# Layer 1's q projection: high and low part of the weights in the two halves of one stationary tile

## The chip, the core and the metric

The kernel runs on one core of a Trainium2 chip. The metric is device time in microseconds (us); the median of 3 runs of the kernel before is 2990.43 us (2990.22 to 2991.2).

## The reference

The input `x` has 8 images of 512 channels and 32 x 32 = 1024 pixels, in float32. Two layers follow one another on every image. Layer 0 is a group norm, an attention with 8 heads of 64 channels, a projection and a residual. Layer 1 is what the change touches:

```python
xf = x.reshape(b, c, n)
q = jnp.einsum('dc,bcn->bnd', Wq, xf) + bq
k = jnp.einsum('dc,bcn->bdn', Wq, xf) + bq[:, None]
energy = jnp.einsum('bnd,bdm->bnm', q, k)
attention = jax.nn.softmax(energy, axis=-1)
v = jnp.einsum('ec,bcn->ben', Wv, xf) + bv[:, None]
out = jnp.einsum('bcj,bij->bci', v, attention)
out = gamma[0] * out.reshape(b, c, h, w) + x
```

`Wq` has 64 rows, and q and k are the same numbers, so the kernel computes them once and calls them g.

## The kernel before, in words

**Precision by parts.** TensorE (PE) reads fp32r operands. Every float32 factor is therefore kept as a high part (the value rounded to fp32r) and a low part (value minus high part), and a product of two factors is three matmuls: high x high, high x low, low x high (`product`, L1086 to L1091). ScalarE (ACT) makes the high part by a copy with rounding, VectorE (DVE) the low part by a subtraction; this runs after every product whose result is a factor of the next.

**Order.** The images come one after another. In each, layer 0's heads run first, then the output projection adds to `x_mid`, the image between the layers. `x_mid` is split into `xh` and `xl` by `mid_hi_part` on ACT (L690) and `mid_lo_part` on DVE (L968), four channel tiles (k) of 128 channels for each half of 512 pixels (n). Then comes layer 1, in an order written out by hand in `LAYER1` (L44), which PE, ACT and DVE all follow: g of half 0, tile 0 of v, g of half 1, tile 1 of v, first half of tile 2 of v, the first pair of score matmuls for the row maxima ("max" 0), second half of tile 2, "max" 1, and so on. Each engine takes its own instructions strictly in its own order. The order on SP's queue (DMAs) is also fixed.

**The stage around the change.** For each half n:

- PE, `project_g` (L1291): for each of the four channel tiles a `product`, 12 matmuls of 128 x 128 by 512 columns, into one 512-column half of the PSUM bank `misc` ("m0" for n = 0, "m1" for n = 1). The 64 columns of the weights stand twice side by side in the 128, so that the 64 rows of g come out twice, in rows 0 to 63 and 64 to 127.
- ACT, `split_g` (L702): three copies with the bias from PSUM, by L705: all 128 rows to `q_hh[0]` (the high part, twice), rows 0 to 63 to `k_h1[0]` and to `k_hl[0]`. The last one counts up `g_hi`.
- DVE, `lo_g` (L986): two subtractions by L989, rows 0 to 63 to `q_lm[0]`, rows 64 to 127 to the lower half of `k_hl[0]`; the second one signals that the PSUM half is drained.

ACT then has `split_v` (L599) for the v tile that PE made meanwhile, DVE has `split_v_lo` (L825), which frees that tile's bank (`s0` or `s1`): PE needs bank `s0` again for tile 2 of v. `max_part` (L1122) of layer 1's tile 0 makes two matmuls (L1140), one for each half of the keys: the first waits until g of half 0 is drained, the second until g of half 1 is drained. DVE takes the row maxima (L849, L847).

**Weights.** High and low parts of all weights are made once at the start and written to DRAM; for Wq that is `wq1_high` and `wq1_raw` (after POOL's subtraction the low part), written by SP at L391 to `qk_hl[HEADS]`. `load_wqk` (L395) brings them into `w_qk[0]` in every image, in head 4's turn. `hf` is a work tile of 128 x 1024.

Of the kernel before, what the change touches and what calls it, by code (L numbers as in the profile page):

```python
# [8 lines left out]
P = 128  # L9
KT = C // P  # L10
# [3 lines left out]
HEADS = 8  # L14
D = C // HEADS
HALF = 512
NH = N // HALF
# [4 lines left out]
F32 = mybir.dt.float32  # L22
F32R = mybir.dt.float32r
ALU = mybir.AluOpType
ACT = mybir.ActivationFunctionType
# [3 lines left out]
MISC = ("m0", "m1")  # L29
# [85 lines left out]
def place(what):  # L115

    kind = what[0]
    if kind in ("v", "v1"):
        return S[what[1] % 2]
    if kind == "s":  # L120
        return S[what[2] % 2]
    if kind == "qk":
        return MISC[what[2]] if what[1] < 2 else "m0"
    if kind == "g":
        return MISC[what[1]]
    return {"pv": "acc", "proj": "m0", "den": "s1"}.get(kind) or OUT_PAIRS[what[1]]
# [46 lines left out]
def pair_of(what):  # L173
    return next(pair for pair in USES if what in USES[pair])
# [24 lines left out]
def attention_kernel(nc, x, wqk, wv, wv1, wp, wq1, pb, norm_w, norm_b, bv1, bq1, gamma, group, ident, out):  # L199
    with ExitStack() as ctx:  # L200
        def sb(name, shape, dt=F32):
            return ctx.enter_context(nc.sbuf_tensor(name, shape, dt))

        def sem(name):
            return ctx.enter_context(nc.semaphore(name))

        qk_hl = nc.dram_tensor("qk_hl", [HEADS + 1, P, 2, KT * P], F32, kind="Internal").ap()
# [21 lines left out]
        xh = sb("xh", [P, KT, N], F32R)  # L229
        xl = sb("xl", [P, KT, N], F32R)  # L230
        w_p_0 = sb("w_p", [P, 2, C], F32R)
        w_p_2 = sb("w_p2", [P, 2, C], F32R)
        w_qk = [sb(f"w_qk{i}", [P, 2, KT, P], F32R) for i in range(2)]
        k_hl = [sb(f"k_hl{i}", [P, N], F32R)[:] for i in range(2)]
        q_hh = [sb(f"q_hh{i}", [P, N], F32R)[:] for i in range(2)]
        q_lm = [sb(f"q_lm{i}", [P, N], F32R)[:] for i in range(2)]
        k_h1 = [sb(f"k_h1{i}", [P, N], F32R) for i in range(2)]
        eh = [sb(f"eh{i}", [P, N], F32R) for i in range(2)]
        el = [sb(f"el{i}", [P, N], F32R) for i in range(2)]
        hf = sb("hf", [P, N])  # L240
# [9 lines left out]
        bq_c, gamma_c = scal[:, 0:1], scal[:, 1:2]  # L250
# [11 lines left out]
        wqk_out, wv_out, w2_out = sem("wqk_out"), sem("wv_out"), sem("w2_out")  # L262
# [9 lines left out]
        wqk_loaded = [sem(f"wqk_loaded{i}") for i in range(2)]  # L272
# [7 lines left out]
        )  # L280
        t1_filled, t1_drained = sem("t1_filled"), sem("t1_drained")
        residual, o_scaled = sem("residual"), sem("o_scaled")
        out_ready, out_done, dve_step = sem("out_ready"), sem("out_done"), sem("dve_step")

        def half(n):
            return slice(n * HALF, (n + 1) * HALF)

        def rows_of(h):
            return slice(D * (h % 2), D * (h % 2) + D)

        def misc(pair):

            return bank["misc"][:, half(MISC.index(pair))]
# [58 lines left out]
        def _(sp):  # L352
# [26 lines left out]
            for i in range(KT):  # L379
                sp.wait_ge(w2_split, i + 1)  # L380
                for part, tile in enumerate((w2_high[i].bitcast(F32), w2_raw[i])):
                    if i < KT // 2:
                        dst = v1_hl[:, part, i * N : (i + 1) * N]
                    else:
                        t = NH * (i - KT // 2)
                        dst = p_hl[t : t + NH, :, part, :].rearrange("t p n -> p t n")
                        tile = tile.rearrange("p (t n) -> p t n", t=NH)
                    sp.dma_start(dst, tile).then_inc(w2_out, 16)
            sp.wait_ge(w2_split, KT + 1)
            for part, tile in enumerate((wq1_high.bitcast(F32), wq1_raw)):  # L390
                sp.dma_start(qk_hl[HEADS, :, part, :], tile).then_inc(w2_out, 16)  # L391
            sp.wait_ge(w_split, KT + 1)
            sp.dma_start(v_hl.rearrange("p a (k n) -> p a k n", k=KT), w_v[:].bitcast(F32)).then_inc(wv_out, 16)

            def load_wqk(h):  # L395
                i = h % 2
                sp.dma_start(w_qk[i][:].bitcast(F32), qk_hl[h].rearrange("p a (k n) -> p a k n", k=KT)).then_inc(
                    wqk_loaded[i], 16
                )

            def load_wp(p):
                sp.dma_start(w_p[p].bitcast(F32), p_hl[p]).then_inc(wp_loaded, 16)
# [38 lines left out]
            def prologue(im):  # L441
                wait_filled(im, ("qk", 0, 1))
                load_wqk(2)
                twin(im, 0)
                wait_filled(im, ("qk", 1, 1))
                load_wqk(3)
                twin(im, 1)
                for n in range(NH):
                    max_row(im, 0, n)
# [14 lines left out]
            def image(b, image_x, image_out, next_x):  # L464
                for h in range(HEADS):
                    if h:
                        spread_denominators(b, h - 1)
                        return_inverses(b, h - 1)
                    if h < LAST:
                        for n in range(NH):  # L470
                            max_row(b, h + 1, n)
                    if h + 4 <= HEADS:
                        wait_filled(b, ("qk", h + 2, 1))
                        load_wqk(h + 4)
                    if h == 5 and next_x is not None:
                        wait_filled(b, ("qk", LAST, 1))
                        load_wqk(1)
                    if h + 2 < HEADS:
                        twin(b, h + 2)
                    if h == 1:  # L480
                        sp.wait_ge(out_done, 16 + b * NH * 16)
                        sp.dma_start(x_mid[:], image_x).then_inc(mid_loaded, 16)
                    if h == 2:
                        wait_filled(b, ("v", ST - 1))
                        load_wp(1)
                    if h == LAST:
                        wait_filled(b, ("s", LAST - 1, ST - 1))
                        load_wp(3)
                        wait_filled(b, LAST_PROJECT)
                        load_wv1(0)  # L490
                        sp.wait_ge(wp1_read, b + 1)
                        load_wv1(1)
# [84 lines left out]
        def _(act):  # L577
# [11 lines left out]
            def wait_filled(im, what, pair=None):  # L589
                act.wait_ge(filled[pair or pair_of(what)], filling(im, what, pair))  # L590
# [58 lines left out]
            def image(b, last):  # L649
# [18 lines left out]
                for h in range(HEADS):  # L668
                    for j in range(ST):
                        i = h * ST + j  # L670
# [30 lines left out]

                def split_g(n):  # L702
                    wait_filled(b, ("g", n))
                    for dst, r in ((q_hh[0], slice(0, P)), (k_h1[0], slice(0, D)), (k_hl[0], slice(0, D))):
                        last_part = nc.scalar.activation(  # L705
                            dst[r, half(n)], misc(MISC[n])[r, :], ACT.Identity, bias=bq_c[r, :]
                        )
                    last_part.then_inc(g_hi, 1)

                def exp1_high(i):  # L710
# [41 lines left out]
        def _(dve):  # L752
# [61 lines left out]
            def drain(ins, what, pair=None):  # L814
                ins.then_inc(drained[pair or pair_of(what)], 1)
# [69 lines left out]
            def image(b, last):  # L885
# [92 lines left out]
                r, c = rows_of(LAST), PIECES[-1]  # L978
# [5 lines left out]
                        mid_lo_part(m, n)  # L984

                def lo_g(n):  # L986
                    dve.wait_ge(g_hi, b * NH + n + 1)
                    for dst, r in ((q_lm[0], slice(0, D)), (k_hl[0], slice(D, P))):
                        low = nc.vector.scalar_tensor_tensor(  # L989
                            out=dst[r, half(n)], in0=misc(MISC[n])[r, :], scalar=bq_c[r, :],  # L990
                            in1=q_hh[0][r, half(n)].bitcast(F32), op0=ALU.add, op1=ALU.subtract,
                        )
                    drain(low, ("g", n))

                for what in LAYER1:
                    if what[0] == "g":
# [68 lines left out]
        def _(pe):  # L1065
# [11 lines left out]
            def wait_free(im, what, pair=None):  # L1077
                pe.wait_ge(drained[pair or pair_of(what)], use(im, what, pair))
# [4 lines left out]
            def fill(ins, what, pair=None):  # L1083
                ins.then_inc(filled[pair or pair_of(what)], 1)

            def product(ps, weights, moving, start, stop):  # L1086

                (w_high, w_low), (m_high, m_low) = weights, moving
                nc.tensor.matmul(ps, w_high, m_high, start=start, stop=False)  # L1089
                nc.tensor.matmul(ps, w_high, m_low, start=False, stop=False)  # L1090
                return nc.tensor.matmul(ps, w_low, m_high, start=False, stop=stop)  # L1091
# [96 lines left out]
            def image(b, last_image):  # L1188
# [72 lines left out]
                for h in range(HEADS):  # L1261
                    for j in range(ST):
                        i = h * ST + j
# [27 lines left out]
                def project_g(n):  # L1291
                    what = ("g", n)
                    if n == 0:
                        pe.wait_ge(wqk_loaded[0], 16 * (b * (HEADS // 2 + 1) + HEADS // 2 + 2))
                    wait_free(b, what)
                    w = w_qk[0]
                    for k in range(KT):
                        pe.wait_ge(mid_lo, b * NH * KT + n * KT + k + 1)
                        last = product(
                            misc(place(what)), (w[:, 0, k, :], w[:, 1, k, :]), (xh[:, k, half(n)], xl[:, k, half(n)]),  # L1300
                            k == 0, k == KT - 1,
                        )
                    fill(last, what)

                def scores1(i):
# [57 lines left out]
                for n in range(NH):  # L1363
                    for j in range(ST):
                        i = n * ST + j
# [63 lines left out]
```

## Time and profile before

| | |
|---|---|
| median of 3 runs | 2990.43 us |
| the profiled execution's own time | 2990.27 us |
| its span, first to last instruction | 2988.5 us |
| PE busy | 2929.6 us, 98% of the span, 12384 matmuls |
| DVE busy | 2122.8 us, 71% |
| ACT busy | 1730.4 us, 58% |
| POOL busy | 416.8 us, 14% |

A share of busy time is a mean over the span. A matmul's recorded duration is longer than the distance to the next one's start, because matmuls overlap in the array; the distance between starts is what a stretch of matmuls costs. The same holds, less strongly, for ACT and DVE, whose next instruction can start a little before the end of the last.

### The profile page before, as it was taken

How to read it: one execution, taken by the hardware profiler on the slowest of the kernel's cores; microseconds unless marked ns; L12 is line 12 of the kernel's file. 1: busy time of each engine (PE TensorE's matmuls, PEld its weight loads, DVE VectorE, ACT ScalarE, POOL GpSimd, SP SyncE). 2: the span in 40 equal slices, each digit the busy share in tenths (PEclk: the TensorE clock that was granted, in tenths of full speed). 3: DMA queues.
4: the chain of work that ended last, by engine and by line, in shares of the span. 5: the costliest groups of instructions: out<-in, count | busy, mean ns of one | idle time of the engine just before them, and what ended most of it. 6: DMA issues, size and time to landing. Idle time of an engine off the chain costs nothing.

```text
span 2988.5 us, 32824 instructions
## 1 busy us (share of the span) xinstructions
PE 2929.6 (98%) x12384; PEld 2377.6 (80%) x12384; DVE 2122.8 (71%) x2910; ACT 1730.4 (58%) x2163; POOL 416.8 (14%) x253
## 2 busy tenths in 40 slices
PE   5999999999999999999999999999999999999998
PEld 4888888878888788888888878888888888888886
DVE  5777667776677766777667776777757777577773
ACT  3777437764377643776447764477545765457653
POOL 2012011120111101111101111011110111101111
PEclk9999999999999999999999999999999999999999
DMA  8111211112121111212112121121211212112110
GB/s 298 59 47 50 71 50 58 46 50 71 50 75 33 54 64 50 75 33 81 36 54 71 43 78 40 49 68 40 78 43 46 70 39 76 43 50 75 26 39 29
DMA packets 88284, 179.96 MB, mean 60 GB/s; under 512 B 42560, under 2 KB 42816, under 8 KB 84672
## 3 DMA queue, kind: packets, MB, share of 16 engines
q1 hardware_dynamic: 88128, 177.88, 18.5%
q8 instruction: 98, 1.61, 0.2%
q14 instruction: 58, 0.48, 0.1%
HBM read 131.47 MB, written 28.02 MB: 53 GB/s over the span
## 4 chain that ended last, share of the span: by engine, by line
PE 92%; DVE 4%; issue 2%; ACT 1%; DMA 1%; POOL 0%; SPq 0%; POOLq 0%; DVEq 0%; ACTq 0%
PE ps_s L1146 9%; PE ps_s L1147 9%; PE ps_misc L1140 8%; PE ps_acc L1197 7%; PE ps_acc L1198 7%; PE ps_acc L1208 7%; PE ps_misc L1089 6%; PE ps_misc L1091 6%; PE ps_misc L1090 5%; PE ps_s L1090 4%; PE ps_s L1089 4%; PE ps_s L1091 4%; DVE el L896 2%; PE ps_misc L1342 2%; PE ps_misc L1343 2%; PE ps_misc L1358 2%
## 5 line engine op out<-in xcount | busy, mean ns | idle before, releaser
L614 ACT ACTIVATE eh<-ps_s 128x1024 fp32r<-128x1024 f32 (+1 forms) x640 | 601.3, 939 | 658.0 <-PE ps_s L1147 656.3
L896 DVE TENSOR_TENSOR el<-ps_s,eh 128x1024 fp32r<-128x1024 f32 (+1 forms) x640 | 710.9, 1111 | 258.2 <-PE ps_acc L1358 154.3
L849 DVE TENSOR_REDUCE mx_half<-ps_misc 128x1 f32<-128x512 f32 x960 | 653.8, 686 | 297.4 <-PE ps_misc L1140 287.7
L617 ACT ACTIVATE ps_s<-ps_s 128x1024 f32<-128x1024 f32 (+1 forms) x640 | 597.6, 934 | 0.0
L1197 PE MATMUL ps_acc<-eh,vh 128*128 128x512 f32 x1024 | 404.8, 395 | 2.8 <-ACT hf L653 1.5
L1198 PE MATMUL ps_acc<-eh,vl 128*128 128x512 f32 x1024 | 403.7, 394 | 0.0
L1146 PE MATMUL ps_s<-q_hh,k_hl 128*128 128x512 f32 x896 | 359.2, 401 | 3.0
L1147 PE MATMUL ps_s<-q_lm,k_h 65*128 65x512 f32 x896 | 355.0, 396 | 0.0
L1208 PE MATMUL ps_acc<-el,vh 128*128 128x512 f32 x1024 | 309.0, 392 | 0.2
L1140 PE MATMUL ps_misc<-k_hl,q_hh 128*128 128x512 f32 x704 | 286.6, 420 | 1.4 <-DVE mx_half L849 1.4
L1140 PEld LDWEIGHTS ps_misc<-k_hl,q_hh 128*128 128x128 f32 x704 | 213.3, 309 | 52.8 <-issue 21.9
L599 ACT ACTIVATE vh<-ps_s 128x512 fp32r<-128x512 f32 x128 | 76.5, 598 | 285.2 <-PE ps_s L1091 285.2
L1089 PE MATMUL ps_misc<-xh,w_qk 128*128 128x512 f32 x576 | 228.1, 396 | 11.1 <-DVE xl L806 9.4
L1208 PEld LDWEIGHTS ps_acc<-el,vh 128*128 128x128 f32 x1024 | 191.6, 188 | 47.1 <-DVE el L896 2.6
L1198 PEld LDWEIGHTS ps_acc<-eh,vl 128*128 128x128 f32 x1024 | 192.9, 188 | 44.7
L1091 PE MATMUL ps_misc<-xh,w_qk 128*128 128x512 f32 x576 | 228.1, 396 | 0.0
L1090 PE MATMUL ps_misc<-xl,w_qk 128*128 128x512 f32 x576 | 226.0, 392 | 0.0
L1197 PEld LDWEIGHTS ps_acc<-eh,vh 128*128 128x128 f32 x1024 | 194.4, 190 | 33.8 <-ACT hf L653 4.9
L1146 PEld LDWEIGHTS ps_s<-q_hh,k_hl 128*128 128x128 f32 x896 | 170.2, 190 | 42.1 <-DVE el L896 12.3
L1090 PE MATMUL ps_s<-w_v,xh 128*128 128x512 f32 x512 | 200.4, 391 | 0.0
L1089 PE MATMUL ps_s<-w_v,xh 128*128 128x512 f32 x512 | 200.2, 391 | 0.0
L1091 PE MATMUL ps_s<-w_v,xl 128*128 128x512 f32 x512 | 199.8, 390 | 0.0
(159 smaller groups left out, 4670.5 us busy)
## 6 DMA issues: line engine op xcount, KB each, us to landing
w_qk<-qk_hl SPq DMA_DIRECT2D x70, 512.0 KB, 3.5
w_v<-v_hl SPq DMA_DIRECT2D x22, 1024.0 KB, 6.6
x_in<-in_x SPq DMA_DIRECT2D x8, 2048.0 KB, 7.8
x_mid<-in_x SPq DMA_DIRECT2D x8, 2048.0 KB, 8.7
out<-x_mid SPq DMA_DIRECT2D x16, 1024.0 KB, 4.4
k_h<-k_hl SPq DMA_DIRECT2D x48, 256.0 KB, 3.0
x_r<-rden_row SPq DMA_DIRECT2D x32, 256.0 KB, 3.4
w_v<-v_hl SPq DMA_DIRECT2D x16, 512.0 KB, 5.4
```

What stands on the lines that cost most here:

```text
L614: nc.scalar.activation(eh[i % 2][:, 0:width], src, ACT.Exp, scale=scale).then_inc(e_hi, 1)
L849: drain(nc.vector.reduce_max(mx_half[h % 2][:, t, n : n + 1], misc(pair), AX_X), what)
L896: nc.vector.tensor_tensor(el[i % 2][:, 0:width], src, eh[i % 2][:, 0:width].bitcast(F32), ALU.subtract).then_inc(emptied, 1)
L1089: nc.tensor.matmul(ps, w_high, m_high, start=start, stop=False)
L1090: nc.tensor.matmul(ps, w_high, m_low, start=False, stop=False)
L1091: return nc.tensor.matmul(ps, w_low, m_high, start=False, stop=stop)
L1140: last = nc.tensor.matmul(ps, q_hh[s][:, queries], k_hl[s][:, half(n)], start=True, stop=True)
L1146: nc.tensor.matmul(ps, k_hl[s][:, keys], q_hh[s][:, half(n)], start=True, stop=False)
L1147: return nc.tensor.matmul(ps, k_h1[h % 2][0 : D + 1, keys], q_lm[s][0 : D + 1, half(n)], start=False, stop=True)
L1197: nc.tensor.matmul(bank["acc"][:, half(n)], head_v(vh, h, key), moving, start=key == 0, stop=False)
L1198: last = nc.tensor.matmul(bank["acc"][:, half(n)], head_v(vl, h, key), moving, start=False, stop=False)
L1208: last = nc.tensor.matmul(bank["acc"][:, half(n)], head_v(vh, h, key), el[i % 2][:, half(a)], start=False, stop=key == ST - 1,)
```

## The change

The stationary tile of 128 columns for layer 1's g now holds the high part of the 64 weight columns in columns 0 to 63 and their low part in columns 64 to 127. PE multiplies it by `xh` and by `xl` of each channel tile: two matmuls in place of three, 8 for each half in place of 12. Rows 0 to 63 of the PSUM half then hold (high weights) x g's input, rows 64 to 127 (low weights) x g's input, and g is the sum of the two halves and the bias.

To add them, ACT first copies rows 64 to 127 to rows 0 to 63 of `hf` (signal `g_low`), DVE adds the upper rows and the bias to that in place (signal `g_sum`), ACT makes four copies of the sum with rounding, 64 rows each (two for `q_hh[0]`, `k_hl[0]`, `k_h1[0]`; signal `g_hi`), and DVE makes the two subtractions from the sum and signals the drained PSUM half as before. SP writes the two halves of the tile at the start with two strided DMAs, and loads only this one tile for layer 1 in each image.

```diff
--- before.py
+++ after.py
@@ -280,6 +280,7 @@
         )
         t1_filled, t1_drained = sem("t1_filled"), sem("t1_drained")
         residual, o_scaled = sem("residual"), sem("o_scaled")
+        g_low, g_sum = sem("g_low"), sem("g_sum")
         out_ready, out_done, dve_step = sem("out_ready"), sem("out_done"), sem("dve_step")
 
         def half(n):
@@ -388,15 +389,20 @@
                     sp.dma_start(dst, tile).then_inc(w2_out, 16)
             sp.wait_ge(w2_split, KT + 1)
             for part, tile in enumerate((wq1_high.bitcast(F32), wq1_raw)):
-                sp.dma_start(qk_hl[HEADS, :, part, :], tile).then_inc(w2_out, 16)
+
+                rows = slice(part * D, part * D + D)
+                sp.dma_start(
+                    qk_hl[HEADS, :, 0, :].rearrange("p (k n) -> p k n", k=KT)[:, :, rows],
+                    tile.rearrange("p (k n) -> p k n", k=KT)[:, :, rows],
+                ).then_inc(w2_out, 16)
             sp.wait_ge(w_split, KT + 1)
             sp.dma_start(v_hl.rearrange("p a (k n) -> p a k n", k=KT), w_v[:].bitcast(F32)).then_inc(wv_out, 16)
 
             def load_wqk(h):
-                i = h % 2
-                sp.dma_start(w_qk[i][:].bitcast(F32), qk_hl[h].rearrange("p a (k n) -> p a k n", k=KT)).then_inc(
-                    wqk_loaded[i], 16
-                )
+                i, parts = h % 2, slice(0, 1 if h == HEADS else 2)
+                sp.dma_start(
+                    w_qk[i][:, parts].bitcast(F32), qk_hl[h].rearrange("p a (k n) -> p a k n", k=KT)[:, parts]
+                ).then_inc(wqk_loaded[i], 16)
 
             def load_wp(p):
                 sp.dma_start(w_p[p].bitcast(F32), p_hl[p]).then_inc(wp_loaded, 16)
@@ -701,10 +707,10 @@
 
                 def split_g(n):
                     wait_filled(b, ("g", n))
-                    for dst, r in ((q_hh[0], slice(0, P)), (k_h1[0], slice(0, D)), (k_hl[0], slice(0, D))):
-                        last_part = nc.scalar.activation(
-                            dst[r, half(n)], misc(MISC[n])[r, :], ACT.Identity, bias=bq_c[r, :]
-                        )
+                    nc.scalar.activation(hf[0:D, half(n)], misc(MISC[n])[D:P, :], ACT.Copy).then_inc(g_low, 1)
+                    act.wait_ge(g_sum, b * NH + n + 1)
+                    for dst in (q_hh[0][0:D, half(n)], q_hh[0][D:P, half(n)], k_hl[0][0:D, half(n)], k_h1[0][0:D, half(n)]):
+                        last_part = nc.scalar.activation(dst, hf[0:D, half(n)], ACT.Copy)
                     last_part.then_inc(g_hi, 1)
 
                 def exp1_high(i):
@@ -984,13 +990,15 @@
                         mid_lo_part(m, n)
 
                 def lo_g(n):
+                    dve.wait_ge(g_low, b * NH + n + 1)
+                    g = hf[0:D, half(n)]
+                    nc.vector.scalar_tensor_tensor(
+                        out=g, in0=misc(MISC[n])[0:D, :], scalar=bq_c[0:D, :], in1=g, op0=ALU.add, op1=ALU.add
+                    ).then_inc(g_sum, 1)
                     dve.wait_ge(g_hi, b * NH + n + 1)
-                    for dst, r in ((q_lm[0], slice(0, D)), (k_hl[0], slice(D, P))):
-                        low = nc.vector.scalar_tensor_tensor(
-                            out=dst[r, half(n)], in0=misc(MISC[n])[r, :], scalar=bq_c[r, :],
-                            in1=q_hh[0][r, half(n)].bitcast(F32), op0=ALU.add, op1=ALU.subtract,
-                        )
-                    drain(low, ("g", n))
+                    high = q_hh[0][0:D, half(n)].bitcast(F32)
+                    nc.vector.tensor_tensor(q_lm[0][0:D, half(n)], g, high, ALU.subtract)
+                    drain(nc.vector.tensor_tensor(k_hl[0][D:P, half(n)], g, high, ALU.subtract), ("g", n))
 
                 for what in LAYER1:
                     if what[0] == "g":
@@ -1296,10 +1304,12 @@
                     w = w_qk[0]
                     for k in range(KT):
                         pe.wait_ge(mid_lo, b * NH * KT + n * KT + k + 1)
-                        last = product(
-                            misc(place(what)), (w[:, 0, k, :], w[:, 1, k, :]), (xh[:, k, half(n)], xl[:, k, half(n)]),
-                            k == 0, k == KT - 1,
-                        )
+
+                        for x_part in (xh, xl):
+                            last = nc.tensor.matmul(
+                                misc(place(what)), w[:, 0, k, :], x_part[:, k, half(n)],
+                                start=k == 0 and x_part is xh, stop=k == KT - 1 and x_part is xl,
+                            )
                     fill(last, what)
 
                 def scores1(i):
```

## Rows read from the trace of the kernel before

**Rows 1.** The page, part 1: busy time, share of the span, instructions.

```profile
PE 2929.6 (98%) x12384; PEld 2377.6 (80%) x12384; DVE 2122.8 (71%) x2910; ACT 1730.4 (58%) x2163; POOL 416.8 (14%) x253
```

**Rows 2.** Who waited for whom, PE: total us, times, longest us.

```profile
PE ps_misc L1089 <- DVE xl L806: 9.4, 1, 9.4
...
PE ps_acc L1140 <- DVE mx_half L847: 1.7, 7, 0.2
```

**Rows 3.** Timeline of PE, first image's q stage: start us, us, what, [idle before].

```profile
310.03 0.47 PE L1089 MATMUL ps_misc<-xh,w_qk 128*128 128x512 f32 x1 [0.20 <-issue]
...
310.34 0.40 PE L1090 MATMUL ps_misc<-xl,w_qk 128*128 128x512 f32 x1
...
315.57 0.39 PE L1089 MATMUL ps_misc<-xh,w_qk 128*128 128x512 f32 x1
...
322.38 0.63 PE L1140 MATMUL ps_misc<-k_hl,q_hh 128*128 128x512 f32 x2
...
322.84 0.39 PE L1089 MATMUL ps_s<-w_v,xh 128*128 128x512 f32 x1
...
334.35 0.85 PE L1140 MATMUL ps_acc<-k_hl,q_hh 128*128 128x512 f32 x2 [0.24 <-DVE mx_half L847]
...
335.04 0.39 PE L1089 MATMUL ps_s<-w_v,xh 128*128 128x512 f32 x1
```

**Rows 4.** Timeline of ACT, same stage.

```profile
309.96 2.49 ACT L690 ACTIVATE xh<-x_mid 128x512 fp32r<-128x512 f32 x4 [2.43 <-DVE x_mid L959]
...
313.05 0.69 ACT L705 ACTIVATE q_hh<-ps_misc,scal 128x512 fp32r<-128x512 f32 x1 [0.60 <-PE ps_misc L1091]
...
313.64 0.67 ACT L705 ACTIVATE k_h<-ps_misc,scal 64x512 fp32r<-64x512 f32 x1
```

**Rows 5.** Timeline of DVE, same stage.

```profile
311.70 2.49 DVE L968 TENSOR_TENSOR xl<-x_mid,xh 128x512 fp32r<-128x512 f32 x4
...
314.91 0.74 DVE L989 SCALAR_TENSOR_TENSOR q_lm<-ps_misc,scal,q_hh 64x512 fp32r<-64x512 f32 x1 [0.72 <-ACT k_hl L705]
...
315.67 0.76 DVE L989 SCALAR_TENSOR_TENSOR k_hl<-ps_misc,scal,q_hh 64x512 fp32r<-64x512 f32 x1
...
316.46 0.69 DVE L825 TENSOR_TENSOR vl<-ps_s,vh 128x512 fp32r<-128x512 f32 x1
...
321.11 0.76 DVE L989 SCALAR_TENSOR_TENSOR k_hl<-ps_misc,scal,q_hh 64x512 fp32r<-64x512 f32 x1
...
322.81 1.29 DVE L849 TENSOR_REDUCE mx_half<-ps_misc 128x1 f32<-128x512 f32 x2 [0.23 <-PE ps_misc L1140]
```

**Rows 6.** Timeline of DVE and PE, same stage of the fifth image, one line each.

```profile
1792.41 0.76 DVE L989 SCALAR_TENSOR_TENSOR k_hl<-ps_misc,scal,q_hh 64x512 fp32r<-64x512 f32 x1
...
1793.67 0.63 PE L1140 MATMUL ps_misc<-k_hl,q_hh 128*128 128x512 f32 x2
```

**Rows 7.** Timeline of ACT in the prologue of the first image.

```profile
51.95 0.59 ACT L604 ACTIVATE k_hl<-ps_misc 64x512 fp32r<-64x512 f32 x1 [2.62 <-PE ps_misc L1091]
...
52.57 0.59 ACT L605 ACTIVATE q_hh<-ps_misc 64x512 fp32r<-64x512 f32 x1
...
53.19 0.63 ACT L610 ACTIVATE q_hh<-q_hh 64x512 fp32r<-64x512 f32 x1
...
75.12 1.03 ACT L614 ACTIVATE eh<-ps_s 128x1024 fp32r<-128x1024 f32 x1 [0.94 <-PE ps_s L1147]
```

**Rows 8.** Timeline of PE, its first full-size matmuls.

```profile
33.52 0.63 PE L1090 MATMUL ps_misc<-xl,w_qk 128*128 128x512 f32 x1
...
36.92 0.40 PE L1089 MATMUL ps_misc<-xh,w_qk 128*128 128x512 f32 x1
```

**Rows 9.** Timeline of SP's queue in the prologue.

```profile
45.68 2.48 SPq L391 DMA_DIRECT2D qk_hl<-hf  x2
```

**Rows 10.** DMA issues by line: KB each, median us from issue to landing.

```profile
qk_hl<-hf SPq DMA_DIRECT2D x2, 256.0 KB, 4.1
```

## The prediction, made before the changed kernel ran

> **What bounds the kernel now.** I read the page's busy times first: PE is busy 98% of the span, DVE 71%, ACT 58% [rows 1]. Then the view of who waited for whom, for PE alone: after the start (9.4 us before its first full-size matmul) its longest kind of wait is 1.7 us in 7 times [rows 2]. So PE runs without a break, and whatever is taken from its work or added to its waiting after the start goes into the time at full price. Then the timelines of the three engines over the stage that is changed, in the first image. On PE the stage is a stream: from 310.34 to 315.57 are 23 starts, 0.2274 us each [rows 3]. But the cover is thin. DVE's last subtraction for g of half 1 ends at 321.11 + 0.76 = 321.87 [rows 5], and the score matmul that needs half 0 starts at 322.38, the one that needs half 1 0.23 later [rows 3]. PE arrives about 0.7 us after its data. In the fifth image the subtraction ends at 1793.17 and the matmuls start at 1793.67, again 0.50 later [rows 6]; I take all 8 images as equal and reckon one.
>
> **What it removes.** 4 matmuls for each half: 4 x 0.2274 = 0.91 us, 1.82 us an image, 14.6 us in all, if PE never waits.
>
> **What it adds: a longer way from g's last matmul to its drained bank.** Before: ACT, then DVE. After: ACT, DVE, ACT, DVE, and both wait inside it, in order, so that the v tile's split behind them waits too. Prices:
> - Signal and start: from the start of the last matmul to the start of the engine waiting for it 0.43 us (322.38 to 322.81) [rows 3, 5]; between ACT and DVE 0.03 after the end (DVE's 316.46 after 315.67 + 0.76; ACT's 53.19 after 52.57 + 0.59) [rows 5, 7]; to PE I take twice that, 0.06, as an estimate.
> - ACT's copy of 64 rows from PSUM 0.59, from SBUF 0.63 (L604, L610) [rows 7]. DVE's sum 0.74 (L989); its subtractions 0.69, like L968, of which four take 2.49, thus start 0.60 apart [rows 5].
> - Neighbours overlap by 0.1 us where all operands start at partition 0 (ACT 313.05 to 313.64 for a duration of 0.69 [rows 4]). They don't where one starts at 64: L604 reads rows 64 to 127 and its successor starts 0.62 later for 0.59 [rows 7]; the L989 that writes rows 64 to 127 is followed after 0.79 for 0.76 [rows 5]. The first copy, the second of the four (to `q_hh[0]` rows 64 to 127) and the second subtraction are such. So four copies take 0.66 + 0.66 + 0.53 + 0.63 = 2.48 us from first start to last end, and the two subtractions start 0.72 apart.
>
> The Trainium skill (ScalarE: Activation LUTs, What ACT_TABLE_LOAD costs) says that back-to-back ACTIVATEs overlap by about 93 ns, without exception. [Rows 4] agree, [rows 7] do not; by the page's rule the four copies would be 0.25 us shorter in each half and the sum below 1.29 us an image, time 3000.6 us.
>
> **The sum, first image.** PE starts g of half 0 at 310.03 as now; the eighth matmul starts at 310.34 + 6 x 0.2274 = 311.70, and its result is there for ACT at 312.13. ACT still has `mid_hi_part` until 309.96 + 2.49 = 312.45 [rows 4], so its first copy runs 312.47 to 313.06. DVE is in `mid_lo_part` (from 311.70, four times [rows 5]) and can start the sum at 314.10: to 314.84. Copies 314.87 to 317.35. Subtractions 317.38, and 318.10 to 318.79: half 0 drained. DVE's split of v tile 0 comes only now, 318.82 to 319.51 (ACT's part of it, from 317.25, is not last). PE meanwhile: v tile 0 from 311.93, g of half 1 from 314.66 (its last `xl` is there at 314.19), v tile 1 from 316.48, and at 319.21 it wants bank `s0` for tile 2, which it gets at 319.57: a wait of 0.36 that now doesn't exist. With 0.08 more for the restart (310.03 to 310.34 is 0.31, not 0.23) and 6 matmuls it is at the score matmul for half 0 at 321.0, for half 1 at 321.25.
>
> Half 1: ACT comes to its first copy after the v split, at 317.25 + 0.62 = 317.87, ends 318.46. DVE comes after its v split, 318.82 + 0.60 = 319.42: sum to 320.16. Copies 320.19 to 322.67. Subtractions 322.70, and 323.42 to 324.11. PE gets half 1 at 324.17, **2.9 us after it wanted it**. A score matmul that starts from a wait costs more: the pair at 334.35, which has waited, is followed by the next at 0.69, the pair at 322.38 at 0.46 [rows 3]; so a single one 0.46. Tile 2's second half then starts at 324.63, where it now starts at 322.84: **1.79 us later an image**, 14.3 us over 8. What is late next is nothing new: DVE's maxima, which now start at 322.81 [rows 5], follow the v tile 1 split at 324.14 to 324.83 and so stay in the same place behind PE; later waits (the 0.24 at 334.35) hang on PE's own results and move with it. There is no later idle time on PE to take the delay up.
>
> The profiled execution took 2990.27 us, 0.16 below the median; 2990.27 + 14.3 = **3004.6 us**.
>
> Edits at nothing: SP's two strided writes of the tile at the start begin at 45.68, take 4.1 us to land [rows 9, 10], and the first consumer behind them, ACT's first exponent, runs at 75.12 [rows 7]; smaller pieces may take several times as long and stay hidden. The halved load of this tile in head 4's turn has three heads of time. PE's two matmuls on one tile still load it twice; that work lies in the wait anyway.
>
> **Bounds.** Below: if every neighbour overlapped by 0.1 us, the chain would end 0.9 us earlier: 0.91 us an image, 2997.6. Above: no overlap anywhere, double hand-offs, copies at 0.69 like L705's [rows 4]: about 1.0 us more an image, 3012.6. I keep 1.79, as every pair is taken from a row with the same starting partitions.
>
> **Rivals.**
> - *PE's clock falls in the wait.* At the start, after 9.4 us of idleness, starts are (36.92 - 33.52) / 8 = 0.425 us apart [rows 8], 512 columns at 1.2 GHz, then 0.2274, the pace of 2.4 GHz. If the new wait did the same, 8 matmuls of 0.20 more are 1.58 us an image: 14.3 + 12.7, 3017.3 us. Against: the wait is 2.9 us, not 9.4; nothing in the trace lies between. The Trainium skill (TensorE: Matmul & The Clock Gate, Why this matters for your kernels) warns of the lower clock after idle gaps between bursts; no row here shows it for a gap of this length. Chance 0.10.
> - *The chain is covered, faster.* PE needs the last subtraction by 321.19, not 324.11. The copies decide: eight of them lie on the chain; at under 0.26 us instead of 0.53 to 0.66, PE never waits: 2990.27 - 14.6 = 2975.7. Every copy row of 512 columns speaks against it. Chance 0.05.
> - *Half of it.* Chain shorter by over 1.0 us, through overlaps and cheaper subtractions that no row shows: within 6 us of now, 2993. Chance 0.07.
>
> **Numbers.** My forecast has 0.78, its own range 2997.6 to 3012.6; the range given is the same, and leaves the clock and the fast cases out. 0.2% (6.0 us) is about what a measurement can tell from no change. Slower 0.87 (forecast and clock, less a little for its low end), same 0.08, faster 0.05.
>
> **What would show it.** PE with 64 matmuls fewer, its busy time down by some 14.6 us, but idle up by about twice that; two new waits of PE in each image, about 0.3 us at tile 2 of v for DVE's L825 and about 2.7 us at the second score matmul of tile 0 for the second subtraction; in that stage four ACT copies over 2.48 us; starts still 0.23 apart after the wait. A wait of under 1 us there, or copies that take half, would prove the sum wrong; starts 0.43 apart after it would prove the clock rival.

## The result, and the profile after

| | before | after |
|---|---|---|
| median of 4 runs | 2990.32 us (2989.62 to 2991.2) | 3012.62 us (3012.15 to 3013.39) |
| ratio | | 1.0074, 95% interval 1.0062 to 1.0087 |
| the profiled execution | 2990.27 us | 3013.39 us |
| its span | 2988.5 us | 3011.6 us |
| mean granted clock of PE over the span | 0.998 | 0.994 |

The changed kernel is 22.3 us slower. The page, part 1, beside [rows 1]:

```profile
PE 2930.6 (97%) x12320; PEld 2374.1 (79%) x12320; DVE 2129.8 (71%) x2926; ACT 1749.3 (58%) x2195; POOL 417.1 (14%) x253
```

PE has its 64 matmuls less, but its busy time has not fallen by 14.6 us: it is 1.0 us above that of before. Matmuls that are left must have become longer. The view of who waited for whom, for PE (line, total us, times, longest us), beside [rows 2]:

```profile
PE ps_misc L1148 <- DVE k_hl L1001: 21.9, 8, 2.7
...
PE ps_acc L1148 <- DVE mx_half L853: 1.9, 8, 0.2
```

The first of these is new: 8 times 2.73 us, once an image, the second score matmul of tile 0 (L1148 is the old L1140) waiting for DVE's second subtraction. The timeline of PE in the first image's stage (start us, duration us, what, [idle before]), beside [rows 3]; the stage starts here 0.29 us later, at 310.32 instead of 310.03:

```profile
310.32 0.47 PE L1309 MATMUL ps_misc<-xh,w_qk 128*128 128x512 f32 x1 [0.20 <-issue]
...
319.28 0.39 PE L1099 MATMUL ps_s<-w_v,xl 128*128 128x512 f32 x1
319.80 0.50 PE L1097 MATMUL ps_s<-w_v,xh 128*128 128x512 f32 x1
...
321.30 0.40 PE L1148 MATMUL ps_misc<-k_hl,q_hh 128*128 128x512 f32 x1
324.43 0.78 PE L1148 MATMUL ps_misc<-k_hl,q_hh 128*128 128x512 f32 x1 [2.73 <-DVE k_hl L1001]
325.01 0.63 PE L1097 MATMUL ps_s<-w_v,xh 128*128 128x512 f32 x1
325.43 0.63 PE L1098 MATMUL ps_s<-w_v,xh 128*128 128x512 f32 x1
...
328.04 0.40 PE L1097 MATMUL ps_s<-w_v,xh 128*128 128x512 f32 x1
```

PE gets bank `s0` at 319.80 (0.23 us after the start at 319.28, as in the stream before it, would have been 319.51), reaches the score matmul of half 0 at 321.30, and that of half 1 at 324.43. **After** the wait the first two starts are 0.58 us apart and the next ones 0.42 to 0.43, until about 327.6; from 328.04 on it is 0.23 again. The view of busy time by stretch (from:to, length, busy of PE, PEld, DVE, ACT, POOL with counts, PE's granted clock, DMA share, GB/s) shows it as granted clock:

```profile
311.00:321.00 10.00, 9.87 (x44) 7.83 (x43) 6.84 (x11) 6.51 (x11) 0.00 (x0) 1.00 0.72 263
324.50:327.50 3.00, 3.00 (x7) 2.39 (x8) 1.70 (x3) 0.00 (x0) 0.00 (x0) 0.50 0.02 5
327.60:331.00 3.40, 3.40 (x16) 2.91 (x15) 2.60 (x4) 0.60 (x1) 0.00 (x0) 1.00 0.00 0
```

Half of full speed, 1.2 GHz, for the 3 us behind the wait; 2.4 GHz before it and after. The timeline of ACT, beside [rows 4]:

```profile
312.76 0.59 ACT L710 ACTIVATE hf<-ps_misc 64x512 f32<-64x512 f32 x1
315.17 1.27 ACT L713 ACTIVATE q_hh<-hf 64x512 fp32r<-64x512 f32 x2 [1.81 <-DVE hf L995]
316.45 0.63 ACT L713 ACTIVATE k_hl<-hf 64x512 fp32r<-64x512 f32 x1
316.99 0.61 ACT L713 ACTIVATE k_h<-hf 64x512 fp32r<-64x512 f32 x1
317.63 0.60 ACT L605 ACTIVATE vh<-ps_s 128x512 fp32r<-128x512 f32 x1
318.25 0.59 ACT L710 ACTIVATE hf<-ps_misc 64x512 f32<-64x512 f32 x1
```

And that of DVE, beside [rows 5]:

```profile
314.40 0.74 DVE L995 SCALAR_TENSOR_TENSOR hf<-ps_misc,scal,hf 64x512 f32<-64x512 f32 x1
317.64 0.68 DVE L1000 TENSOR_TENSOR q_lm<-hf,q_hh 64x512 fp32r<-64x512 f32 x1 [2.50 <-ACT k_h L713]
318.33 0.69 DVE L1001 TENSOR_TENSOR k_hl<-hf,q_hh 64x512 fp32r<-64x512 f32 x1
319.05 0.69 DVE L831 TENSOR_TENSOR vl<-ps_s,vh 128x512 fp32r<-128x512 f32 x1
319.66 0.73 DVE L995 SCALAR_TENSOR_TENSOR hf<-ps_misc,scal,hf 64x512 f32<-64x512 f32 x1
...
323.59 0.69 DVE L1001 TENSOR_TENSOR k_hl<-hf,q_hh 64x512 fp32r<-64x512 f32 x1
```

These are the sum's way: ACT's first copy, DVE's sum, ACT's four copies, DVE's two subtractions, the v split behind them, and then half 1 the same way. The engines idle between them for each other (DVE waits 2.50 us for the copies, twice an image).

How long the stage is can be read from the timelines of PE, from the first matmul of g of half 0 to the first of layer 1's attention, which is this one in the first image of the kernel before:

```profile
343.15 0.40 PE L1342 MATMUL ps_misc<-eh,vh 128*128 128x512 f32 x1
```

and this one after:

```profile
346.51 0.40 PE L1352 MATMUL ps_misc<-eh,vh 128*128 128x512 f32 x1
```

In the first image 33.12 us before (310.03 to 343.15) and 36.19 after (310.32 to 346.51). Over the 8 images it is 33.11 to 33.17 before; after it is 36.10 to 36.19 in images 1, 3, 5 and 7 and 36.39 to 36.43 in images 2, 4, 6 and 8. That is 25.1 us more in all. The span grew by 23.1: the stretches between the stages of images 1 and 2, and of 4 and 5, were 1.2 and 1.3 us longer in the kernel before, where PE waited for an exponential of ACT twice (1.3 us of idle time on its list, the row below; counted by starts, the wait in the first of these stretches and the slower restart behind it make up all 1.2 us). The changed kernel's list has no such row.

```profile
PE ps_acc L1197 <- ACT eh L614: 1.3, 2, 0.6
```

### The profile page after: what moved, and what is told of

Its sections match the earlier page's. It is cut to its first block, busy times and chain, and to the rows that moved or that the text cites. A ratio compares the mean times of both kernels' runs of the same rounds, so it can differ in the third digit from the quotient of the medians.

```text
span 3011.6 us, 32744 instructions
## 1 busy us (share of the span) xinstructions
PE 2930.6 (97%) x12320; PEld 2374.1 (79%) x12320; DVE 2129.8 (71%) x2926; ACT 1749.3 (58%) x2195; POOL 417.1 (14%) x253
## 4 chain that ended last, share of the span: by engine, by line
PE 84%; DVE 10%; ACT 3%; issue 2%; DMA 0%; SPq 0%; POOL 0%; POOLq 0%; DVEq 0%
PE ps_s L1154 9%; PE ps_s L1155 9%; PE ps_misc L1148 8%; PE ps_acc L1205 7%; PE ps_acc L1206 7%; PE ps_acc L1216 6%; PE ps_misc L1099 4%; PE ps_misc L1097 4%; PE ps_misc L1098 4%; PE ps_s L1098 3%; PE ps_s L1097 3%; PE ps_s L1099 3%; DVE el L902 3%; PE ps_misc L1352 2%; PE ps_misc L1353 2%; PE ps_acc L1368 2%
## 5 line engine op out<-in xcount | busy, mean ns | idle before, releaser
L1148 PE MATMUL ps_misc<-k_hl,q_hh 128*128 128x512 f32 x704 | 290.3, 423 | 23.3 <-DVE k_hl L1001 21.9
L1148 PEld LDWEIGHTS ps_misc<-k_hl,q_hh 128*128 128x128 f32 x704 | 213.9, 309 | 76.8 <-DVE k_hl L1001 24.1
L1097 PE MATMUL ps_misc<-xh,w_qk 128*128 128x512 f32 x512 | 202.7, 396 | 9.4 <-DVE xl L812 9.4
L1097 PE MATMUL ps_s<-w_v,xh 128*128 128x512 f32 x512 | 204.9, 400 | 1.1
L1098 PE MATMUL ps_s<-w_v,xh 128*128 128x512 f32 x512 | 204.1, 399 | 0.0
L1099 PE MATMUL ps_misc<-xh,w_qk 128*128 128x512 f32 x512 | 203.1, 397 | 0.0
L1098 PE MATMUL ps_misc<-xl,w_qk 128*128 128x512 f32 x512 | 200.9, 392 | 0.0
```

What stands on the lines that cost most here:

```text
L1148: last = nc.tensor.matmul(ps, q_hh[s][:, queries], k_hl[s][:, half(n)], start=True, stop=True)
```

## The experiments

The theory after the result: an image loses 1.7 us to data that come late and another 1.3 to 1.6 us to PE's lower clock behind the wait, while the 1.82 us of saved matmuls lie inside that wait. Rivals: the saved matmuls are not saved (the packed tile is slow); the 25 us are all late data, and the clock comes with them at no cost; the lower clock needs no long wait. Diffs are against the changed kernel; medians are of 4 to 10 runs, each beside runs of the kernel before on the same chip (its medians there: 2990.8, 2990.5 and 2991.1 us).

### The packed tile without its sum

```diff
-                    nc.scalar.activation(hf[0:D, half(n)], misc(MISC[n])[D:P, :], ACT.Copy).then_inc(g_low, 1)
-                    act.wait_ge(g_sum, b * NH + n + 1)
...
+                    for dst, r in ((q_hh[0], slice(0, P)), (k_h1[0], slice(0, D)), (k_hl[0], slice(0, D))):
...
-                    dve.wait_ge(g_low, b * NH + n + 1)
...
+                    for dst, r in ((q_lm[0], slice(0, D)), (k_hl[0], slice(D, P))):
...
```

> Leaves out the adding of the two halves of the rows (and with it the low weights' share of g): 8 matmuls a half as in the changed kernel, but ACT's three copies and DVE's two subtractions as in the kernel before. Theory (the packed tile saves its matmuls in full, and the loss comes from the sum's way alone): PE reaches the second score matmul of tile 0 about 0.7 us after its data, no wait there, clock 2.4 GHz throughout; 64 x 0.2274 us less, 2975.7 us. Rival (two matmuls from one tile in a row, or the packed tile, cost PE more than 0.2274 each): 2990 us or more.

Measured: 2974.25 us, ratio 0.9944 (0.9929 to 0.9959). The stage takes 31.30 to 31.34 us, 1.8 less than before. The timeline of PE, first image:

```profile
309.60 0.47 PE L1307 MATMUL ps_misc<-xh,w_qk 128*128 128x512 f32 x1 [0.20 <-issue]
...
320.13 0.63 PE L1146 MATMUL ps_misc<-k_hl,q_hh 128*128 128x512 f32 x2
```

The score pair at 320.13 waits for nothing, 10.53 us after the stage's start (before: 322.38 - 310.03 = 12.35). So the matmuls are saved in full, also with the same tile loaded twice in a row; what is lost, the sum's way loses.

### A third matmul put back

```diff
-                        for x_part in (xh, xl):
+                        for i, x_part in enumerate((xh, xl, xl)):
...
```

> The changed kernel with a third matmul on each channel tile (low part of x a second time, so g is not the reference's): PE has all its 64 matmuls back, the way of the sum is unchanged. Theory (the end is set by the sum's way, PE's saved work lies in the wait, and it is the long wait that brings the lower clock): the wait at the second score matmul falls from 2.73 us to 1.1 to 1.5, tile 0's score matmul comes at the same place against the stage's start, the clock stays at 2.4 GHz, 1.79 us an image over the kernel before: 3002 to 3005 us, 8 to 10 us faster than the changed kernel with 64 matmuls more. Rival A (PE's work is on the path): 3012.6 + 14.6 = 3027 us. Rival B (the clock falls after any wait of over 1 us): 3012 to 3015 us, starts 0.43 us apart after the wait.

Measured: 3003.86 us, ratio 1.0045 (1.003 to 1.006), mean clock 0.998. **64 matmuls more than the changed kernel, and 8.8 us faster.** Who waited for whom:

```profile
PE ps_misc L1148 <- DVE k_hl L1001: 10.9, 8, 1.4
```

PE's timeline, first image:

```profile
310.90 0.47 PE L1309 MATMUL ps_misc<-xh,w_qk 128*128 128x512 f32 x1 [0.21 <-issue]
...
325.01 0.60 PE L1148 MATMUL ps_misc<-k_hl,q_hh 128*128 128x512 f32 x1 [1.35 <-DVE k_hl L1001]
325.45 0.40 PE L1097 MATMUL ps_s<-w_v,xh 128*128 128x512 f32 x1
325.69 0.39 PE L1098 MATMUL ps_s<-w_v,xh 128*128 128x512 f32 x1
```

The second score matmul starts 14.11 us after the stage's start (310.90 to 325.01); in the changed kernel it is also 14.11 (310.32 to 324.43). So PE's work is not on the path there, the sum's way is. The wait is 1.33 to 1.36 us instead of 2.73, the first start behind it comes after 0.44 us (0.43 with the filled wait of the next section), the ones from then on are 0.23 apart, and the stage takes 34.83 to 34.86 us in every image: 1.72 more than before. Against 36.10 to 36.43, that is the sum's way without the clock.

### The wait filled

```diff
                     elif t == 0:
+                        if n:
+                            wait_free(im, ("max", HEADS, 1))
+                            for _ in range(11):
+                                nc.tensor.matmul(
+                                    bank["acc"][:, half(0)], xh[:, 0, 0:P], xh[:, 0, half(0)], start=True, stop=True
+                                )
                         wait_drained(im, ("g", n))
```

> The changed kernel with 11 matmuls of no use (into the free bank acc) between the two score matmuls of tile 0, where PE waits. Theory (as for the third matmul): 11 x 0.2274 = 2.5 us of the wait are filled, some 0.3 us of it are left, the data come at the same time, the clock stays at 2.4 GHz, and the time is that of the sum's way alone, 3002 to 3005 us. Rival (the whole 25 us are the late data, the lower clock costs nothing): 3012.6 us as the changed kernel.

Measured: 3003.17 us, ratio 1.0041 (1.0026 to 1.0056). The timeline of PE, first image:

```profile
320.90 2.69 PE L1145 MATMUL ps_acc<-xh 128*128 128x512 f32 x11
323.81 0.59 PE L1154 MATMUL ps_misc<-k_hl,q_hh 128*128 128x512 f32 x1 [0.21 <-DVE k_hl L1001]
324.24 0.39 PE L1097 MATMUL ps_s<-w_v,xh 128*128 128x512 f32 x1
```

The filler occupies PE from 320.90, 0.21 us of the wait are left, and the score matmul comes 14.11 us after the stage's start (309.70), as in the last two kernels. The stage is 34.83 to 34.84 us in all images. The data are as late as ever; only the clock has changed. The two experiments price it alike: 36.27 (mean of the changed kernel's 8 stages) - 34.84 = 1.43 us an image, 11.4 us in all, and the late data 34.84 - 33.13 = 1.71, 13.7 us.

### The first copy signalled at once

```diff
...
-                    for dst in (q_hh[0][0:D, half(n)], q_hh[0][D:P, half(n)], k_hl[0][0:D, half(n)], k_h1[0][0:D, half(n)]):
+                    nc.scalar.activation(q_hh[0][0:D, half(n)], hf[0:D, half(n)], ACT.Copy).then_inc(g_hi, 1)
+                    for dst in (q_hh[0][D:P, half(n)], k_hl[0][0:D, half(n)], k_h1[0][0:D, half(n)]):
                         last_part = nc.scalar.activation(dst, hf[0:D, half(n)], ACT.Copy)
-                    last_part.then_inc(g_hi, 1)
+                    last_part.then_inc(g_rest, 1)
...
                         wait_drained(im, ("g", n))
+                        pe.wait_ge(g_rest, im * NH + n + 1)
```

> The changed kernel with DVE's two subtractions released by the first of ACT's four copies (the only one that they read) instead of the fourth; PE waits for the other three by a semaphore of its own. Theory (what is late are ACT's copies and DVE's passes one after another): three copies, 1.85 us, leave the chain of each half; half 1 is complete at about 321.7 (the fourth copy's end) instead of 324.1 on the first image's scale, PE waits 0.5 to 1.0 us, clock 2.4 GHz: 0.4 to 1.0 us an image faster than the kernel before, 2982 to 2987 us. Rival (the late part is the added hand-offs and waiting order, not the copies): a wait of 2 us or more stays, 3000 us or more.

Measured: 2985.52 us, ratio 0.9982 (0.9973 to 0.9992): with the first copy signalled by itself, the change is faster than the kernel before. From the list of PE's waits:

```profile
PE ps_misc L1150 <- ACT k_h L714: 7.7, 8, 1.0
```

DVE's timeline, first image:

```profile
314.99 0.74 DVE L996 SCALAR_TENSOR_TENSOR hf<-ps_misc,scal,hf 64x512 f32<-64x512 f32 x1
316.43 0.68 DVE L1001 TENSOR_TENSOR q_lm<-hf,q_hh 64x512 fp32r<-64x512 f32 x1 [0.70 <-ACT q_hh L712]
...
320.93 0.68 DVE L1001 TENSOR_TENSOR q_lm<-hf,q_hh 64x512 fp32r<-64x512 f32 x1 [0.70 <-ACT q_hh L712]
```

DVE idles 0.70 us for the copies instead of 2.50. What ends PE's wait (0.94 to 0.97 us, clock kept) is now ACT's fourth copy. The stage is 32.61 to 32.65 us.

### The copy that nobody needs yet, later

```diff
-                    for dst in (q_hh[0][D:P, half(n)], k_hl[0][0:D, half(n)], k_h1[0][0:D, half(n)]):
+                    for dst in (q_hh[0][D:P, half(n)], k_hl[0][0:D, half(n)]):
...
+                    if what == ("v1b", 2):
+                        nc.scalar.activation(k_h1[0][0:D, :], hf[0:D, :], ACT.Copy)
```

(The removed line is that of the last kernel, on which this one builds.)

> The kernel with the early first copy, and besides the copy to k_h1, which no score matmul of the maxima reads, taken out of the chain: one copy of both halves after ACT's split of v tile 2. Theory (ACT's copies in a row are what is late): ACT comes to the v split and to half 1's first copy 0.53 us earlier, half 1's last copy and DVE's second subtraction both end about 320.7 to 320.9 on the first image's scale, PE wants them at 320.8: wait under 0.3 us, nearly all of the 14.6 us saved, 2975 to 2978 us. Rival (DVE's place behind the v split holds half 1 back whatever ACT does): a wait of 0.6 us or more stays, 2980 us or more.

Measured: 2977.37 us, ratio 0.9957 (0.9943 to 0.997). PE's list has no row for half 1 any more, but the stage is 31.76 to 31.78 us, 0.46 more than without the sum. PE's timeline of the first image shows where:

```profile
321.00 1.07 PE L1152 MATMUL ps_misc<-k_hl,q_hh 128*128 128x512 f32 x2
321.91 0.39 PE L1100 MATMUL ps_s<-w_v,xh 128*128 128x512 f32 x1
```

The pair is merged into one row, but the next matmul starts 0.91 us after it instead of 0.46: the second of the pair still comes late.

### The second score matmul behind other work

```diff
-                    if what[0] == "max":
+                    if what == ("max", HEADS, 0):
+                        max_part(b, HEADS, 0, only=0)
+                    elif what[0] == "max":
                         max_part(b, *what[1:])
+                    if what == ("v1b", 2):
+                        max_part(b, HEADS, 0, only=1)
```

(On top of the last kernel, in PE's order alone.)

> The kernel with the late copy to k_h1, and PE's second score matmul of tile 0 (the one that needs half 1) moved behind the second half of v tile 2, 6 matmuls or 1.4 us later. In the run before, the pair at tile 0 was followed by the next matmul after 0.91 us instead of 0.46, 0.45 us an image. Theory: those 3.6 us go, as PE has work of its own while half 1 is completed, and DVE's maximum of that half, 0.9 us later, is taken up by its idle time: 2973 to 2975 us, the time of the packed tile without its sum. Rival (DVE's maxima become late and PE waits for their banks): the wait moves to a later tile, 2977 us or more.

Measured: 2975.31 us, ratio 0.9947 (0.9934 to 0.9961): **15.8 us faster than the kernel before and 37 faster than the change as it stood**, with the full sum. PE's timeline, first image:

```profile
321.25 0.39 PE L1152 MATMUL ps_misc<-k_hl,q_hh 128*128 128x512 f32 x1
...
322.88 0.39 PE L1152 MATMUL ps_misc<-k_hl,q_hh 128*128 128x512 f32 x1
323.11 0.62 PE L1152 MATMUL ps_acc<-k_hl,q_hh 128*128 128x512 f32 x2
```

The second score matmul (322.88) starts from no wait, the stage is 31.30 to 31.34 us in all images, as without the sum. The median lies 0.3 us over what was expected.

### How long a wait costs the clock

Two more kernels change only what PE does in the wait. The first has 3 filling matmuls instead of the 11 of the filled wait:

```diff
-                            for _ in range(11):
+                            for _ in range(3):
```

> The changed kernel with 3 in place of 11 matmuls of no use where PE waits: the data come at the same time, the wait is 2.73 - 3 x 0.2274 = 2.05 us. This lies between the wait that kept the clock (1.35 us, with the third matmul) and the one that lost it (2.73 us). If the clock falls here too: starts of 0.43 us after the wait in most images, 3009 to 3013 us. If it stays: 3002 to 3005 us. The theory of the wait does not say which; I expect it to stay.

Measured: 3003.58 us, ratio 1.0045 (1.0031 to 1.0058). All 8 waits are 2.05 us. The timeline of PE in the sixth image:

```profile
2169.35 0.59 PE L1154 MATMUL ps_misc<-k_hl,q_hh 128*128 128x512 f32 x1 [2.05 <-DVE k_hl L1001]
2169.78 0.39 PE L1097 MATMUL ps_s<-w_v,xh 128*128 128x512 f32 x1
...
2170.47 0.40 PE L1097 MATMUL ps_s<-w_v,xh 128*128 128x512 f32 x1
2170.71 0.57 PE L1098 MATMUL ps_s<-w_v,xh 128*128 128x512 f32 x1
2171.07 0.63 PE L1099 MATMUL ps_s<-w_v,xl 128*128 128x512 f32 x1
2171.49 1.06 PE L1154 MATMUL ps_acc<-k_hl,q_hh 128*128 128x512 f32 x2
```

Here, and in no other image, the starts go to 0.42 us, from 1.4 us after the wait has ended (2170.71) on; this image's stage takes 36.39 us, the other seven 34.85 or 34.86. The expectation (it stays) holds for seven of eight images of this execution.

The second breaks the wait in two with a single matmul:

```diff
+                        if n:
+                            wait_free(im, ("max", HEADS, 1))
+                            pe.wait_ge(g_hi, im * NH + 2)
+                            nc.tensor.matmul(
+                                bank["acc"][:, half(0)], xh[:, 0, 0:P], xh[:, 0, half(0)], start=True, stop=True
+                            )
```

> The changed kernel with one matmul of no use in the middle of PE's wait, released by ACT's last copy (g_hi): the wait of 2.73 us becomes one of about 1.3 us, a matmul of 0.23 us, and one of about 1.2 us, so that no unbroken gap is longer than those that kept the clock, while PE is idle for nearly as long as before. If the unbroken gap decides, the clock stays and the time is that of the sum's way, 3002 to 3005 us. If the little work in the whole stretch decides, starts of 0.43 us follow in most images and the time is 3011 to 3014 us. I expect the second, as a single matmul is little work.

Measured: 3008.81 us, ratio 1.0058 (1.0044 to 1.0072); its four runs lie far apart, 3002.8 to 3011.5, and the profiled one is the slowest. PE's timeline of the first image:

```profile
321.20 0.40 PE L1154 MATMUL ps_misc<-k_hl,q_hh 128*128 128x512 f32 x1
322.91 0.47 PE L1145 MATMUL ps_acc<-xh 128*128 128x512 f32 x1 [1.31 <-ACT k_h L713]
324.33 0.79 PE L1154 MATMUL ps_misc<-k_hl,q_hh 128*128 128x512 f32 x1 [0.95 <-DVE k_hl L1001]
324.91 0.63 PE L1097 MATMUL ps_s<-w_v,xh 128*128 128x512 f32 x1
325.34 0.63 PE L1098 MATMUL ps_s<-w_v,xh 128*128 128x512 f32 x1
```

Two waits of 1.31 and 0.95 us, each no longer than ones that cost nothing in the kernels above, and the starts behind them are 0.43 apart. The clock fell in 7 of the 8 images of this execution; only the last one's stage took 34.86 us. So a matmul in the middle does not reliably save it, and "the longest unbroken gap decides" is out. But the median is 2 us below the 3011 to 3014 that were expected, and the same program does not fall the same number of times: PE's mean granted clock was 0.994, 0.998, 0.996 and 0.995 in the four runs of 3011.5, 3002.8, 3007.1 and 3010.6 us. The fastest has the clock and the time of the kernels without a fall. What exactly the chip compares stays open here.

| PE's wait at half 1, us | images with the lower clock | kernel |
|---|---|---|
| 0.21 to 0.24 | 0 of 8 | 11 filling matmuls |
| 0.94 to 0.97 | 0 of 8 | first copy signalled at once |
| 1.33 to 1.36 | 0 of 8 | third matmul put back |
| 2.05 | 1 of 8 | 3 filling matmuls |
| 2.73 | 8 of 8 | the change |
| 1.31 and 0.95, one matmul between | 7 of 8 | a single matmul |

(Each of one profiled execution; for the last row this is the slowest of four.)

## Why the prediction was right, and where it was not

**The sum's way: right, step by step.** The changed kernel's times, with 0.29 us taken off for the later start of the stage:

| step | predicted | measured |
|---|---|---|
| half 0: first copy starts | 312.47 | 312.47 |
| half 0: sum starts | 314.10 | 314.11 |
| half 0: four copies | 314.87 to 317.35 | 314.88 to 317.31 |
| half 0: second subtraction ends | 318.79 | 318.73 |
| tile 2 of v gets bank `s0` (319.80 on the trace) | 319.57 | 319.51 |
| half 1: first copy starts | 317.87 | 317.96 |
| half 1: second subtraction ends | 324.11 | 323.99 |
| second score matmul starts | 324.17 | 324.14 |
| tile 2's second half starts | 324.63 | 324.72 |

No step is off by more than 0.12 us; at the second score matmul two errors cancel, as the subtraction ends 0.12 earlier and PE starts 0.15 behind it (324.28 to 324.43) where 0.06 was estimated. Late data were reckoned at 1.79 us an image, and the kernels with the wait partly filled measure 1.71. The rule on overlaps, read from [rows 4] and [rows 7] with their starting partitions, held for the four copies: they took 2.43 us against 2.48. The two copies at 315.17 run for 1.27 us together, without an overlap, and the two from 316.45 on start 0.54 apart. By the 93 ns of the Trainium skill (ScalarE: Activation LUTs, What ACT_TABLE_LOAD costs) for every pair, the four would have taken 2.23 us, as an estimate; here the rows decide, not the page's single figure. The rule failed at one place: ACT's v split starts 0.64 us after the last copy (316.99 to 317.63), in all 16 halves, though all operands of both start at partition 0. The prediction had this pair overlap by 0.1 (317.25; measured 317.34), and that is the 0.09 us by which half 1's first copy is late. Why this pair does not overlap is not shown.

**The clock: the rival came true, and I had it at 0.10.** The step that failed is "against: the wait is 2.9 us, not 9.4; nothing in the trace lies between". That was an absence of evidence, and I let it stand as evidence against. Its price was read well: 1.58 us an image from the start's 8 slow matmuls [rows 8], 1.43 measured (1.29 in the odd images, 1.57 in the even ones). So 14.3 us were forecast, and 13.7 of late data and 11.4 of clock came, less 2.0 outside the stage. The forecast of 3004.6 us was that of the sum's way alone, and the two kernels that have the wait but not the clock came out at 3003.9 and 3003.2. The measured 3012.6 lies at the very top of the range, which had its upper end for another reason (no overlaps, slower copies). That the range still reaches it is luck: what it was widened for is not what made the time longer, as the same way of the sum without the falls takes 3003 to 3004 us. The measured time lies below the rival's 3017.3 for three causes: 0.08 us an image less of late data, 0.15 less for the clock, and 2.0 us outside the stage, where the profiled run of before had the two waits for ACT (3017.3 - 0.6 - 1.2 - 2.0 = 3013.5, against 3013.39 of the profiled execution).

The Trainium skill (TensorE: Matmul & The Clock Gate, Why this matters for your kernels) warns of the lower clock after idle gaps between bursts, and the trace agrees in kind: 8 waits of 2.73 us, 8 falls to 1.2 GHz. These waits are shorter than the gaps that the page names; the measurement decides.

**The other rivals.** "Covered, faster" named the copies as what decides, though it wanted them faster; with three of them taken out of DVE's way, and then one of these three taken out of ACT's chain as well, the time went below that of the kernel before, to 2985.5 and 2977.4 us. "Half of it" needed a chain over 1.0 us shorter; it was at most 0.12 us shorter. The saving of 14.6 us was right as well: without the sum it is 16.6 us by medians, 1.8 us a stage by the timelines.

**Signs to look for.** The two new waits are there: 2.73 us (2.7 was said), and at tile 2 of v a distance of 0.52 us between the starts at 319.28 and 319.80 instead of 0.23, 0.29 more (0.3 was said). PE's busy time was to fall by 14.6 us; it rose by 1.0, mainly since slow matmuls count as busy. That was the first row to show the clock. (A small part is the waits alone: with the third matmul, the waits and no fall, PE's busy time is 2932.4 us, 2.8 above that of before for the same number of matmuls.) Span minus busy grew from 58.9 to 81.0 us, by less than twice 14.6. The clock is not the reason, as it lengthens the span and the busy time alike. A matmul's recorded end lies behind the next one's start, so the two delays of 2.90 and 0.29 us, counted by starts, show as only 2.73 and 0.13 us of idle time.

## What to carry to other kernels

Where one engine is busy 98% of the time, work taken from it is only worth something if nothing else stands on its path a moment later: compute when its data will be there, before counting matmuls. A longer way over other engines is cheap as long as each step signals what the next one reads and no more (here the first of four copies), and as long as the waiting engine has work of its own to do. And a wait of 2.7 us on TensorE can cost nearly as much again behind it (1.43 us of clock after 1.71 us of late data): here even useless matmuls in the wait made the kernel 9 us faster than idleness did.

## What the runs showed of the hardware that was not expected

That a wait as short as 2.73 us, eight times in 3012 us, costs the clock each time, and that one matmul in its middle does not reliably prevent it: it did so in one image of eight in the profiled execution, and in a varying number of them by the times and clocks of the other runs. The fall can also come late: in the even images of the changed kernel, and in the one image with the 2.05 us wait, PE ran 4 to 5 matmuls 0.23 us apart after the wait and only then slowed down, so that the slow matmuls need not be the ones next to their cause. And neighbours on ACT and DVE overlap by 0.1 us or not at all. No pair in the stage with an operand that starts at partition 64 overlapped (0.64 us from copy to copy for a duration of 0.63, 0.70 between DVE's subtractions for 0.68), and the pairs that start at partition 0 did (0.54 for 0.63 on ACT, 0.61 for 0.69 on DVE), except the last copy and the v split behind it (0.64 for 0.61).
